# Products and sums on VectorE, and five small joined pairs between stretches of packed tiles

## The diff under test

- The products of the pair tiles and of the packed tiles, and the sums for the joined pairs, are made by VectorE, at fixed units of its order. Their stores to DRAM are issued by ScalarE. GpSimd keeps the small scale sums and the settings to one.
- Groups 35 and 36, and 37 and 38, of two tiles each, are joined (one chunk a pair). Groups 32, 33 and 34 move from between pairs to the head, which has 27 units.
- The pairs (26, 30), (25, 29) and (24, 28), of two chunks each, and the two new ones are run between six stretches of six packed tiles. The first five stretches accumulate in banks 4 to 7 and are drained, the last in banks 0 to 3.
- Packed tiles have 12 weight slots in place of 20, and 7 operand places in place of 12.

```diff
-JOINED = [(26, 30), (25, 29), (24, 28), (20, 27), (19, 23), (18, 22), (13, 17), (12, 16), (14, 21), (11, 15),
-          (9, 10), (7, 8),
-          (6, 5), (4, 3), (2, 1), (0, -1)]
+JOINED = [(20, 27), (19, 23), (18, 22), (13, 17), (12, 16), (14, 21), (11, 15),
+          (9, 10), (7, 8), (6, 5), (4, 3), (2, 1), (0, -1)]
+BIG = len(JOINED)
+JOINED += [(26, 30), (35, 36), (25, 29), (37, 38), (24, 28)]
-RINGS = RAW - CHUNKS + 2
+RINGS = 12
+LATE_AT = {"B11": 12, "B12": 14, "B21": 16, "B22": 18}
...
-BETWEEN = dict(enumerate(SMALL[5:8] + [h for h in _alone if h[1] <= CAP]))
-HEAD = SMALL[:5] + SMALL[8:] + [h for h in _alone if h[1] > CAP]
+BETWEEN = {2: h for h in _alone if h[1] <= CAP}
+HEAD = SMALL + [h for h in _alone if h[1] > CAP]
...
+STRETCH = PACKS // (len(JOINED) - BIG + 1)
 FINAL_BANK = 0
+PACK_UNIT = {}
 for _n in range(PACKS):
     _s = _n % RINGS
+    _stretch, _within = divmod(_n, STRETCH)
+    _bank = FINAL_BANK if _stretch == len(JOINED) - BIG else BT
+    PACK_UNIT[_n] = len(UNITS)
     _load0 = add_load(f"K{_n % 8}", [_s], pack=_n)
-    _u = add_unit("pack", _load0, _s, 1, pack=_n, banks=_final_banks, opens=_n == 0)
+    _u = add_unit("pack", _load0, _s, 1, pack=_n, banks=tuple(range(_bank, _bank + BT)), opens=_within == 0)
     _slot_lo[_s] = _u + 1
+    if _within == STRETCH - 1 and _bank != FINAL_BANK:
+        for _m in range(BT):
+            add_drain(_u, _bank + _m, _m, ONE)
+        joined_pair(BIG + _stretch)
...
+PROD_AT = {2: 2, 3: 2, 4: 6, 5: 7, 6: 9, 7: 10, 8: 13, 9: 14, 10: 16, 11: 17, 12: 18, 13: 19, 14: 22, 15: 23}
+SUMS_AT = {4: 1, 8: 2, 15: 3, 21: 4, 25: 5, ALONE_END + 5: 6}
+for _q, _packs in PACK_TIME.items():
+    for _j, _k in enumerate(_packs):
+        PROD_AT[PT + _k] = PAIR_FIRST[_q] + 2 + _j * (PAIR_FIRST[_q + 1] - PAIR_FIRST[_q] - 3) // 6
...
 for _n in range(TWOS):
-    BUILD_AT["two", _n] = PAIR_FIRST[-1] + 11 + 2 * _n if _n < CHUNKS // 2 else PACK_UNIT[2 * _n] - 5
+    BUILD_AT["two", _n] = PAIR_FIRST[BIG - 1] + 11 + 2 * _n if _n < CHUNKS // 2 else PACK_UNIT[2 * _n] - 5
...
+            def multiply(f):
...
+                dve.wait_ge(gathered[s], GATHER_DONE[f])
+                nc.vector.tensor_tensor(prod[0:rows, prod_slot(f), :], left[0:rows, s, :], right[0:rows, s, :],
+                                        ALU.mult).then_inc(prod_ready, 1)
...
             for u, unit in enumerate(UNITS):
+                for f in PRODS_BEFORE.get(u, []):
+                    multiply(f)
+                if u in SUMS_AT:
+                    sums_of(SUMS_AT[u])
                 for kind, n in BUILDS_BEFORE.get(u, []):
                     build_lo(kind, n)
```

More of the change, by code:

```diff
@@ L173 @@
     loads: tuple = ()
-JOINED = [(26, 30), (25, 29), (24, 28), (20, 27), (19, 23), (18, 22), (13, 17), (12, 16), (14, 21), (11, 15),
-          (9, 10), (7, 8),
-          (6, 5), (4, 3), (2, 1), (0, -1)]
+JOINED = [(20, 27), (19, 23), (18, 22), (13, 17), (12, 16), (14, 21), (11, 15),
+          (9, 10), (7, 8), (6, 5), (4, 3), (2, 1), (0, -1)]
+BIG = len(JOINED)
+JOINED += [(26, 30), (35, 36), (25, 29), (37, 38), (24, 28)]
 CAP = 2 * CHUNKS
 LAST = 6
-RINGS = RAW - CHUNKS + 2
+RINGS = 12
+LATE_AT = {"B11": 12, "B12": 14, "B21": 16, "B22": 18}
+LATE_EXTRA = [RAW - 1]
+NORM_AT = 20
 def chunks_of(q):
@@ L266, with joined_pair @@
 PAIR_FIRST = []
-for _q, (_i, _k) in enumerate(JOINED):
+def joined_pair(_q):
+    global _regions, _t_count
+    _i, _k = JOINED[_q]
     _c = chunks_of(_q)
@@ L271 @@
     PAIR_FIRST.append(len(UNITS))
-    _shift = 3 * (_q % 2) if _c == 2 else 0
-    if _q and chunks_of(_q - 1) > 2:
+    _shift = 3 if _c == 2 else 0
+    if 0 < _q < BIG and chunks_of(_q - 1) > 2:
         _regions = {"B11": _regions["B22"], "B12": _regions["B21"], "B21": _regions["B11"], "B22": _regions["B12"]}
-    _at = {kind: base + _shift for kind, base in _regions.items()}
+    _at = {kind: base + _shift for kind, base in _regions.items()} if _q < BIG else LATE_AT
     _load = {}
@@ L278 @@
         _load[_kind] = add_load(_kind, range(_at[_kind], _at[_kind] + _c), group=_g, chunks=_c)
-    _places = [CHUNKS * (n + 1) - 1 for n in range(_extra)]
+    _places = [CHUNKS * (n + 1) - 1 for n in range(_extra)] if _q < BIG else LATE_EXTRA[:_extra]
     if _extra:
@@ L301 @@
             _last[_what] = _u
-        if _q == len(JOINED) - 1:
+        if _q == BIG - 1:
             LAST_PAIR[_what] = len(UNITS)
@@ L338 @@
         _slot_lo[_s] = _last["E"] + 1
+for _q in range(BIG):
+    joined_pair(_q)
     if _q in BETWEEN:
         _g, _lo, _hi = BETWEEN[_q]
-        _slots = [CHUNKS * n + 2 for n in range(_hi - _lo + 1)] if _lo == 1 else [RAW - 1]
-        plain_group(len(HEAD) + _q, _g, _lo, _hi, _slots, 4)
+        plain_group(len(HEAD) + _q, _g, _lo, _hi, [RAW - 1], 4)
 PAIR_END = len(UNITS)
+STRETCH = PACKS // (len(JOINED) - BIG + 1)
 FINAL_BANK = 0
-_final_banks = tuple(range(FINAL_BANK, FINAL_BANK + BT))
+PACK_UNIT = {}
 for _n in range(PACKS):
     _s = _n % RINGS
+    _stretch, _within = divmod(_n, STRETCH)
+    _bank = FINAL_BANK if _stretch == len(JOINED) - BIG else BT
+    PACK_UNIT[_n] = len(UNITS)
     _load0 = add_load(f"K{_n % 8}", [_s], pack=_n)
-    _u = add_unit("pack", _load0, _s, 1, pack=_n, banks=_final_banks, opens=_n == 0)
+    _u = add_unit("pack", _load0, _s, 1, pack=_n, banks=tuple(range(_bank, _bank + BT)), opens=_within == 0)
     _slot_lo[_s] = _u + 1
-PACK_UNIT = {n: PAIR_END + n for n in range(PACKS)}
+    if _within == STRETCH - 1 and _bank != FINAL_BANK:
+        for _m in range(BT):
+            add_drain(_u, _bank + _m, _m, ONE)
+        joined_pair(BIG + _stretch)
 N_UNITS = len(UNITS)
-FIRST_SUMS = len(DRAINS)
 PACK_COUNT = {}
@@ L377 @@
 S_ORDER = [c for c in CHUNK_ORDER if c <= CHUNKS]
-BUILDS = [("first", 1), ("first", 2), ("S", 1), ("K", 2), ("S", 2)] + [("T", PT - n) for n in range(4)]
+BUILDS = [("first", 1), ("first", 2), ("K", 2), ("S", 1), ("S", 2)] + [("T", PT - n) for n in range(4)]
 for _c in S_ORDER[2:]:
@@ L382 @@
 BUILT = {b: n + 1 for n, b in enumerate(BUILDS)}
[L384 to L390, removed]
+PACK_TIME = {6 + n: range(6 * n, 6 * n + 6) for n in range(PACKS // 6)}
+BUILD_AT = {("K", 2): 4, ("S", 1): 7, ("S", 2): 10, ("T", PT): 11, ("T", PT - 1): 11, ("T", PT - 2): 13, ("T", PT - 3): 14,
+            ("K", 3): 17, ("S", 3): 19, ("K", 4): 20, ("S", 4): 23, ("K", 5): 24,
+            ("S", 5): ALONE_END + 3, ("K", 6): ALONE_END + 4, ("S", 6): ALONE_END + 9}
+PROD_AT = {2: 2, 3: 2, 4: 6, 5: 7, 6: 9, 7: 10, 8: 13, 9: 14, 10: 16, 11: 17, 12: 18, 13: 19, 14: 22, 15: 23}
[3 more added lines that the diff above has]
+        PROD_AT[PT + _k] = PAIR_FIRST[_q] + 2 + _j * (PAIR_FIRST[_q + 1] - PAIR_FIRST[_q] - 3) // 6
+PRODS_BEFORE = {}
+for _f, _u in PROD_AT.items():
+    PRODS_BEFORE.setdefault(_u, []).append(_f)
+STORE_LAG = 5
 for _n in range(TWOS):
-    BUILD_AT["two", _n] = PAIR_FIRST[-1] + 11 + 2 * _n if _n < CHUNKS // 2 else PACK_UNIT[2 * _n] - 5
+    BUILD_AT["two", _n] = PAIR_FIRST[BIG - 1] + 11 + 2 * _n if _n < CHUNKS // 2 else PACK_UNIT[2 * _n] - 5
 BUILDS_BEFORE = {}
@@ L395 @@
     BUILDS_BEFORE.setdefault(BUILD_AT[_b], []).append(_b)
-TWO_PLACES = [(c, at, used) for at, used in ((0, "P1"), (4, "P6"), (6, "P7"), (2, "P4")) for c in range(0, CHUNKS, 2)]
+TWO_PLACES = [(c, at, used) for at, used in ((0, "P1"), (4, "P6"), (6, "P7"), (2, "P4")) for c in (2, 4) if (c, at) != (2, 2)]
 def built_for(unit):
@@ L672, in _ @@
                 gather(f)
-            for q in range(len(JOINED)):
+            for q in range(BIG):
                 for n in later_loads[q]:
@@ L681, in _ @@
             for n in range(PACKS):
+                if n % STRETCH == STRETCH // 2 and BIG + n // STRETCH < len(JOINED):
+                    for k in later_loads[BIG + n // STRETCH]:
+                        load(k)
                 while d < TWOS and BUILD_AT["two", d - TWO_SLOTS] + 4 <= PACK_UNIT[n]:
@@ L690, in _ @@
             sp.wait_ge(lo_ready, PAIR_END)
-            for dst, src in ((w_raw[:, RINGS, :], gamma), (w_raw[:, RINGS + 1, :], beta)):
+            for dst, src in ((w_raw[:, NORM_AT, :], gamma), (w_raw[:, NORM_AT + 1, :], beta)):
                 sp.dma_start(dst, src.to_broadcast([P, OUT])).then_inc(norm_in, 16)
@@ L699, in _, with ones @@
         def _(pool):
+            def ones(f):
+                n = LEAD if f < PT else D - LEAD
+                if f < PT:
+                    pool.wait_ge(first_prod, SELECTED)
+                else:
+                    pool.wait_ge(prod_ready, prod_count(f - GATHER))
+                nc.gpsimd.memset(right[0:n, f % GATHER, :], 1.0).then_inc(ones_set, 1)
+            nc.gpsimd.memset(scale[:, :, ONE:ONE + 1], 1.0).then_inc(scales_ready, 1)
+            pool.wait_ge(scales_ready, 1)
+            ones(TILE_ORDER.index(PT))
+            pool.wait_ge(x_in, 16)
+            for q, (i, k) in enumerate(JOINED):
+                i, k = (ONE if g < 0 else g for g in (i, k))
```

(56 more changed lines are left out.)

## What the kernel has to compute

```python
pw = x[:, pairs[:, 0]] * x[:, pairs[:, 1]]
tp = x[:, trips[:, 0]] * x[:, trips[:, 1]] * x[:, trips[:, 2]]
feats = jnp.concatenate([x, pw, tp], axis=1)
h = feats @ W + b
mu, var = jnp.mean(h, -1, keepdims=True), jnp.var(h, -1, keepdims=True)
y = relu((h - mu) * lax.rsqrt(var + 1e-5) * gamma + beta)
```

## The kernel as it stood

| | before |
|---|---|
| time, median of 3 (lowest to highest) | 891.21 us (890.15 to 891.65) |
| profiled execution: its own time, and its span | 890.28 us, 888.5 us |
| PE (TensorE matmul) busy | 861.9 us, 97%, 3,734 matmuls |
| DVE (VectorE) busy | 744.1 us, 84%, 832 instructions |
| ACT (ScalarE) busy | 321.7 us, 36% |
| POOL (GpSimd) busy | 129.4 us, 15%, 149 instructions |
| mean granted TensorE clock | 0.995 |

### Its profile

How to read it: one execution, slowest core, us unless ns; L and a number is a source line. 1 busy time by engine, 2 the same in 40 slices (tenths; PEclk the granted TensorE clock), 3 DMA queues, 4 the chain that set the end, 5 groups by cost and what they waited for, 6 DMA issues and landing times.

```text
span 888.5 us, 10553 instructions
## 1 busy us (share of the span) xinstructions
PE 861.9 (97%) x3734; PEld 703.1 (79%) x3734; DVE 744.1 (84%) x832; ACT 321.7 (36%) x374; POOL 129.4 (15%) x149
## 2 busy tenths in 40 slices
PE   7799899999999999999999999999999999999996
PEld 4677687787888888888887878888888888888885
DVE  4788989988999988879899897998998988965426
ACT  3333233422333433333333333334333435445321
POOL 3746003000000000003140040500404100000000
PEclk9999999999999999999999999999999999999998
DMA  8885531350135141429492845828449271359701
GB/s 232 246 251 151 190 122 56 131 190 13 36 119 196 54 154 36 142 94 293 179 297 83 267 147 209 277 83 287 139 177 291 92 271 50 119 186 274 186 1 47
DMA packets 74686, 141.41 MB, mean 159 GB/s; under 512 B 9305, under 2 KB 9305, under 8 KB 74633
## 3 DMA queue, kind: packets, MB, share of 16 engines
q1 hardware_dynamic: 66889, 120.22, 42.5%
q0 software_dynamic: 4144, 13.57, 4.0%
q10 hardware_dynamic: 3600, 6.95, 2.6%
HBM read 126.09 MB, written 14.61 MB: 158 GB/s over the span
## 4 chain that ended last, share of the span: by engine, by line
PE 81%; DVE 10%; issue 4%; POOL 2%; DMA 1%; SPq 1%; ACT 0%; DVEq 0%; ACTq 0%; POOLq 0%
PE psum L959 27%; PE psum L961 27%; PE psum L960 27%; DVE acc L893 4%; DVE w_lo L866 3%; DVE w_raw L883 2%; DMA right<-x_t 1%; SPq L643 1%; PE psum L952 1%; DVE a_lo L859 0%; DMA w_raw<-sel 0%; ACT w_hi L826 0%; POOL sums L744 0%; POOL prod L731 0%; POOL scale L768 0%
## 5 line engine op out<-in xcount | busy, mean ns | idle before, releaser
L959 PE MATMUL psum<-w_hi,a_hi 128*128 128x512 f32 x1242 | 487.2, 392 | 15.2 <-DVE w_lo L866 13.4
L960 PE MATMUL psum<-w_lo,a_hi 128*128 128x512 f32 x1242 | 485.0, 391 | 0.0
L961 PE MATMUL psum<-w_hi,a_lo 128*128 128x512 f32 x1242 | 484.9, 390 | 0.0
L826 ACT CAST w_hi<-w_raw 128x1024 fp32r<-128x1024 f32 (+1 forms) x328 | 285.3, 888 | 505.4 <-DVE w_raw L883 279.2
L866 DVE TENSOR_TENSOR w_lo<-w_raw,w_hi 128x1024 fp32r<-128x1024 f32 (+1 forms) x328 | 353.1, 1093 | 52.6 <-ACT w_hi L826 51.6
L959 PEld LDWEIGHTS psum<-w_hi,a_hi 128*128 128x128 f32 x1242 | 234.2, 189 | 73.2 <-DVE w_lo L866 22.4
L961 PEld LDWEIGHTS psum<-w_hi,a_lo 128*128 128x128 f32 x1242 | 234.1, 188 | 49.0
L960 PEld LDWEIGHTS psum<-w_lo,a_hi 128*128 128x128 f32 x1242 | 234.1, 188 | 48.3
L893 DVE SCALAR_TENSOR_TENSOR acc<-psum,scale,acc 128x512 f32<-128x512 f32 x284 | 198.3, 743 | 68.6 <-PE psum L961 68.5
L883 DVE TENSOR_TENSOR w_raw<-w_raw 128x1024 f32<-128x1024 f32 (+1 forms) x136 | 167.4, 1231 | 0.9 <-DMA w_raw<-w 0.4
L731 POOL TENSOR_TENSOR prod<-left,right 128x512 f32<-128x512 f32 (+1 forms) x50 | 71.6, 1438 | 468.9 <-DMA right<-p_list 458.7
(11 more groups left out here) (34 smaller groups left out, 71.9 us busy)
## 6 DMA issues: line engine op xcount, KB each, us to landing
w_raw<-w SPq DMA_DIRECT2D x16, 1536.0 KB, 8.7
w_raw<-w SPq DMA_DIRECT2D x17, 768.0 KB, 5.8
w_raw<-w SPq DMA_DIRECT2D x12, 1024.0 KB, 6.5
w_raw<-w SPq DMA_DIRECT2D x8, 1280.0 KB, 7.0
w_raw<-w SPq DMA_DIRECT2D x18, 512.0 KB, 7.9
q_list<-prod POOLq DMA_DIRECT2D x35, 256.0 KB, 3.8
left<-q_list SPq DMA_DIRECT2D x9, 512.0 KB, 5.3
p_list<-prod POOLq DMA_DIRECT2D x16, 256.0 KB, 3.9
```

Source lines behind the costliest of these rows:

```text
L826: nc.scalar.copy(w_hi[0:rows, unit.ring:unit.ring + unit.width, :], w_raw[0:rows, unit.raw:unit.raw + unit.width, :]).then_inc(hi_ready, 1)
L959: nc.tensor.matmul(psum[:, bank, :], hi, wh, start=start, stop=False, skip_group_check=True)
L960: nc.tensor.matmul(psum[:, bank, :], hi, wl, start=False, stop=False, skip_group_check=True)
L961: return nc.tensor.matmul(psum[:, bank, :], lo, wh, start=False, stop=stop, skip_group_check=True)
```

## On the chip

New time over old: 1.0742, so slower.

| | before | after |
|---|---|---|
| time, median of 4 (lowest to highest) | 891.41 us (890.15 to 891.65) | 956.45 us (953.28 to 961.06) |
| ratio, 95% interval | | 1.0742 (1.0723 to 1.076) |
| profiled execution: time, span | 890.28, 888.5 us | 961.06, 959.3 us |
| PE busy, matmuls | 861.9 us, 3,734 | 882.0 us, 3,722 |
| DVE busy | 744.1 us, 84% | 772.2 us, 81% |

A forecast was written before the change was run, and what follows sets the result against it. The prediction took TensorE to bound the kernel, VectorE close behind. Its sum: 14 (one-chunk pairs) + 4 (two-chunk pairs) - 2.7 (matmuls) - 5 (stretch behind head) - 3 (head) = +7.3 us, 898.5 us, range 885 to 911.

The forecast's parts named there:

- The 36 packed products, 0.68 us each, fit beside TensorE: On VectorE in the packed stretches: 36 products of 0.68 us each fit beside TensorE's work, adding nothing to the sum.
- The one-chunk pairs, 7 us of waiting each: Pairs 35 with 36 and 37 with 38: VectorE needs 17.9 us against TensorE's 9.5, so 7 us waiting each, 14 in all.
- The two-chunk pairs, 1.5 us each: Three pairs moved among packed tiles: 24.5 us of VectorE against 21.7 of TensorE, some 1.5 us waiting each, 4 in all.
- Head and the stretch behind it, 8 us gained: Stretch behind the head gives back about 5 of its 7.6 us; the head gains 3 us, splits falling from 1.010 to 0.681.
- 12 matmuls fewer, 2.7 us: Joining 35 with 36 and 37 with 38 removes 12 matmuls from TensorE, saving 2.7 us.

## Looking back

### Why the prediction was wrong

The main cause of the measured 65 us: VectorE, which follows a fixed order, was made to wait for gathers that SyncE's queue issues only after weight loads that are themselves held up. This is 43 us. With the packed products placed later in VectorE's order (the first of each pair by six units), and nothing else changed, the kernel took 913.3 us in place of 956.4; with the first two gathers put ahead of each pair's weight loads instead, 913.7 us in one execution. The other 22 us are the new order, less a little that VectorE gains as the place of the products. Of these, 19.5 us went when the two one-chunk pairs were plain groups again (893.8 us), which also left out two of the five places where a pair parts the packed tiles.

- **"The 36 packed products, 0.68 us each, fit beside TensorE": the step that failed.** Their size was right (0.683 us, 34.2 us for all 50) and they do fit: with the products later, TensorE did 2,194 matmuls between 200 and 700 us, against 2,188 before the change and 1,997 with the change. What was left out, and so stood at nothing in the sum, is when their data comes. Moving an operation to another engine moves its waits too: GpSimd stood idle before its products for 458.7 us with little harm, and in VectorE's order 43.3 us of such waits held every split behind them. The row with those 458.7 us was on the page of the kernel before.
- **The clock, not in the sum.** After the 3.1 us gap at 371 us nine matmuls ran 0.43 us apart in place of 0.23, and 400 to 500 us was granted 0.92 of the clock. That is part of the 43 us, and it went with the waits (1.00 with the products later).
- **The one-chunk pairs, 7 us of waiting each: right in kind, too small.** They lost 9.3 and 9.2 us. VectorE has 17.9 us of work in one for TensorE's 9.5, and three operand builds of 1.2 us fall in, not two. Taking both pairs out gave 19.5 us back. Leaving out only their 28 drains gave 4.7 us: 6.8 us came off the first pair's own stretch and 4.6 us off the second's, but then the packed weights behind them were late, since their loads queue behind the next pair's. How much of the pairs' cost is VectorE's work alone is therefore shown for their stretches, not for the kernel.
- **The two-chunk pairs, 1.5 us each: right.** Windows on the three of them show 1.7, 1.7 and 1.6 us.
- **Head and the stretch behind it, 8 us gained: did not come.** With the products later, the first 200 us hold 745 matmuls against 750 before. Splits did fall, from 1.010 to 0.686 us each in the first 80 us, but VectorE now also makes products and sums and waits for their gathers (4.1 and 3.6 us), and it was the limit there already: from 80 to 120 us of the changed kernel it is busy for 39.2 us, and TensorE does 137 matmuls, against 144 before. The Trainium skill, "SBUF — State Buffer", section "SBUF: two separate sides", says that an operation of VectorE with two inputs in SBUF and one of GpSimd that reads SBUF lock one shared pair of ports against each other; the falling splits agree with it. What the whole move from GpSimd to VectorE gains, its own work on VectorE included, is 3.8 us: in the new order the kernel took 917.2 us with products, sums and stores on GpSimd, and 913.3 us with them on VectorE and the packed products later.
- **12 matmuls fewer, 2.7 us: right,** and small against what it took to save them.

That the kernel would be slower was forecast, but for two thirds of the loss this was luck: 43 of the 65 us come from a wait that the sum did not have. Without that wait the kernel is 22 us slower than before (913.3 us), where 7.3 us were forecast (898.5 us). Most of this second miss is the 8 us of gain that did not come and the 4.5 us by which the one-chunk pairs cost more.

### What to carry to other kernels

Before an operation goes to an engine that works in a fixed order, read what the old engine waited for ahead of it, not only how long it takes: idle time that was free there can be charged to everything behind it on the new engine. Then compare the place of the operation with when its transfer is issued and how long it takes to land, looking at what stands ahead of that transfer in its queue; here either a later place or an earlier issue was enough. And a saving of matmuls is worth taking only where the engine that prepares them has time: the 12 matmuls (2.7 us) saved here came with 32 more drains, 12 of the two pairs and 20 of the parted stretches, and eight more subtractions, where these could not run ahead.

### What the runs showed that was not expected

- Once a stretch is no longer held by one engine, the next limit can be close behind it: 10.4 us of drains taken from each of two pairs gave back 4.7 us of the time in all, as the packed weights behind them then came late (ScalarE waited 8.0 us for the first).
- When such a load goes out is set by the first blocked one ahead of it in the queue: moving the operand loads back by four units changed nothing (909.1 against 908.7 us), since a pair's load, waiting 15.1 us for its slots, stood ahead.
- With four more plain groups of two tiles in the head, 35 units in place of 27, the first 200 us held 756 matmuls in place of 745.
